# Halved first batch of x on two load queues, split opening products, a reordered last attention step and two store queues in an attention and expert layer kernel

## What was changed

The opening. The two halves of the first batch of x are loaded first, one on SyncE's queue and one on ScalarE's; wq and wk follow, one on each queue, and wv is issued only after the hi half of wq. The statistics, the inverse square root and the shift of the first batch are computed per half. The ones products go from 68 to 52. The wqk product is run as three passes over all its blocks (hi hi, lo hi, hi lo), each with a wait of its own. `T1(0)` stands ahead of the transposes of wv. VectorE, not ScalarE, copies wqk_hi. The first Q product goes to banks 6 and 7 and runs its passes in the order in which the halves arrive.

The last attention step. Its output product goes to banks 4 and 5 and starts with the two passes that need only the hi half of the first two blocks of pT; the router's logits come behind them. The banks of the two early shared expert batches are renamed accordingly. GpSimd's lo half of the last two experts' weights is cut in two: one expert before the inverse square root of the last batch, the other behind three row scatters of the batch before.

The end. The four stores of the last batch alternate between SyncE's and ScalarE's queues.

```diff
-    WARM = 68
+    WARM = 52
...
+        def q_banks(i):
+            return bank[6:8] if isinstance(i, int) and i == 0 else T1_BANKS
...
-            return bank[4:6] if b == EARLY - 1 else bank[6:8]
+            return bank[4:6] if b == 0 else bank[6:8]
...
-                at = [2, 4, 6, 2][FK * b + f]
+                at = [2, 6, 4, 2][FK * b + f]
...
+        def store_last_rows(eng, j):
+            eng.wait_ge(S["last_added"], j + 1)
+            eng.dma_start(out_v[ORDER[B - 1]][:, j * D:(j + 1) * D], res[B - 1][:, j, :]).then_inc(S["out_done"], 16)
+
+        def load_first_half(eng, h, landed):
+            cols = slice(h * NT * D // 2, (h + 1) * NT * D // 2)
+            eng.dma_start(x[:, 0, :, :].rearrange("p j d -> p (j d)")[:, cols], x_v[0][:, cols]).then_inc(S[landed], 16)
+
         @block.sync
         def _(sp):
-            for h in range(2):
-                cols = slice(h * NT * D // 2, (h + 1) * NT * D // 2)
-                sp.dma_start(x[:, 0, :, :].rearrange("p j d -> p (j d)")[:, cols], x_v[0][:, cols])\
-                    .then_inc(S["x0_in" if h == 0 else "x0b_in"], 16)
+            load_first_half(sp, 0, "x0_in")
+            sp.dma_start(wq[:, :, :], wq_in.rearrange("(k p) e -> p k e", p=P)).then_inc(S["w_in"], 16)
...
-            for j in range(NT):
-                store_last_rows(j)
+            for j in range(0, NT, 2):
+                store_last_rows(sp, j)
...
+                    if c == 3 and isinstance(i, int) and i == B - 2:
+                        lo_of_last_pair(1).then_inc(S["we_l"], 1)
...
+                return g.tensor_tensor(we_lo[:, cols], we_raw[:, cols], we_hi[:, cols].bitcast(F32), ALU.subtract)
...
-                    lo_of_last_pair()
+                    lo_of_last_pair(0)
...
+            hold("pm0_half", 1)
+            g.tensor_tensor(rstd[0][:, 0:NT // 2], var_eps[0][:, 0:NT // 2], minus_half[:, 0:NT // 2], ALU.pow)\
+                .then_inc(S["pm0_half"], 1)
             hold("pm0", 1)
-            g.tensor_tensor(rstd[0][:, :], var_eps[0][:, :], minus_half[:, :], ALU.pow).then_inc(S["pm0"], 2)
+            g.tensor_tensor(rstd[0][:, NT // 2:NT], var_eps[0][:, NT // 2:NT], minus_half[:, NT // 2:NT], ALU.pow)\
+                .then_inc(S["pm0"], 2)
...
-            a.dma_start(wq[:, :, :], wq_in.rearrange("(k p) e -> p k e", p=P)).then_inc(S["w_in"], 16)
+            load_first_half(act, 1, "x0b_in")
             a.dma_start(wk[:, :, :], wk_in.rearrange("(k p) e -> p k e", p=P)).then_inc(S["wk_in"], 16)
-            a.dma_start(wv[:, :, :], wv_in.rearrange("(k p) e -> p k e", p=P)).then_inc(S["wv_in"], 16)
             act.wait_ge(S["w_in"], 16)
             hi(wq_hi[:, :, :], wq[:, :, :], "wqk_raw_hi")
+            a.dma_start(wv[:, :, :], wv_in.rearrange("(k p) e -> p k e", p=P)).then_inc(S["wv_in"], 16)
             act.wait_ge(S["wk_in"], 16)
             hi(wk_hi[:, :, :], wk[:, :, :], "wqk_raw_hi")
-            act.wait_ge(S["ln0"], 1)
+            act.wait_ge(S["ln0_half"], 1)
             for j in range(NT // 2):
                 last = a.activation(xn[:, j, :], x[:, 0, j, :], ACT.Identity, bias=shift[0][:, j:j + 1],
                                     scale=rstd[0][:, j:j + 1])
             last.then_inc(S["xn_ready"], 1)
-            act.wait_ge(S["wqk_done"], 1)
-            hi(wqk_hi[:, :, :].rearrange("p k d -> p (k d)"), bank[0][:, :], "wqk_h")
             xT(0)
             act.wait_ge(S["wvT_done"], 1)
-            hi(wvT_hi[:, :, :].rearrange("p k d -> p (k d)"), bank[1][:, :], "wqk_h")
+            hi(wvT_hi[:, :, :].rearrange("p k d -> p (k d)"), bank[1][:, :], "wvT_h")
...
+            for j in range(1, NT, 2):
+                store_last_rows(act, j)
...
+                at = 6 if below(i, B - 1) else 4
...
-            stats(0, 0)
-            hold("mv0", 1)
-            v_.tensor_scalar(var_eps[0][:, :], mean_var[0][:, :, 1], EPS, None, ALU.add).then_inc(S["pm0"], 1)
+            first, second = range(0, NT // 2), range(NT // 2, NT)
+
+            def stats_of_half(half, landed, bn, mv, pm):
+                dve.wait_ge(S[landed], 16)
+                for j in half:
+                    last = v_.bn_stats(stat[0][:, j, :], x[:, 0, j, :])
+                last.then_inc(S[bn], 1)
+                hold(bn, 1)
+                for j in half:
+                    last = v_.bn_aggr(mean_var[0][:, j, :], stat[0][:, j, :])
+                last.then_inc(S[mv], 1)
+                hold(mv, 1)
+                v_.tensor_scalar(var_eps[0][:, half.start:half.stop], mean_var[0][:, half.start:half.stop, 1], EPS, None,
+                                 ALU.add).then_inc(S[pm], 1)
+
+            def shift_of_half(half, ln):
+                cols = slice(half.start, half.stop)
+                v_.scalar_tensor_tensor(shift[0][:, cols], mean_var[0][:, cols, 0], -1.0, rstd[0][:, cols], ALU.mult,
+                                        ALU.mult).then_inc(S[ln], 1)
+
+            stats_of_half(first, "x0_in", "bn0_half", "mv0_half", "pm0_half")
+            stats_of_half(second, "x0b_in", "bn0", "mv0", "pm0")
             dve.wait_ge(S["wqk_raw_hi"], 1)
             lo(wq_lo[:, :, :], wq[:, :, :], wq_hi[:, :, :], "wqk_raw_lo")
+            dve.wait_ge(S["pm0_half"], 2)
+            shift_of_half(first, "ln0_half")
             dve.wait_ge(S["wqk_raw_hi"], 2)
             lo(wk_lo[:, :, :], wk[:, :, :], wk_hi[:, :, :], "wqk_raw_lo")
             dve.wait_ge(S["pm0"], 3)
-            v_.scalar_tensor_tensor(shift[0][:, :], mean_var[0][:, :, 0], -1.0, rstd[0][:, :], ALU.mult, ALU.mult)\
-                .then_inc(S["ln0"], 1)
+            shift_of_half(second, "ln0")
             hold("ln0", 1)
-            for j in range(NT // 2, NT):
+            for j in second:
                 last = v_.tensor_scalar(xn[:, j, :], x[:, 0, j, :], rstd[0][:, j:j + 1], shift[0][:, j:j + 1],
                                         ALU.mult, ALU.add)
             last.then_inc(S["xn0_half"], 1)
-            dve.wait_ge(S["wqk_h"], 1)
+            dve.wait_ge(S["wqk_done"], 1)
+            v_.tensor_copy(wqk_hi[:, :, :].rearrange("p k d -> p (k d)"), bank[0][:, :]).then_inc(S["wqk_h"], 1)
+            hold("wqk_h", 1)
...
+            def wqk_pass(l, r, start=False, stop=False):
+                for m in range(DK):
+                    for k in range(DK):
+                        last = t_.matmul(bank[0][:, m * D:(m + 1) * D], l[:, k, m * P:(m + 1) * P], r[:, k, :],
+                                         start=(start and m == 0 and k == 0), stop=(stop and m == DK - 1 and k == DK - 1),
+                                         skip_group_check=True)
+                return last
+
+            def first_Q():
+
+                for k in range(DK):
+                    pe.wait_ge(S["xh"], k + 1)
+                    if k == 0:
+                        pe.wait_ge(S["wqk_h"], 1)
+                    for m in range(DK):
+                        t_.matmul(q_banks(0)[m][:, :], wqk_hi[:, k, m * P:(m + 1) * P], xT_hi[:, k, :], start=(k == 0),
+                                  stop=False)
+                pe.wait_ge(S["wqk_l"], 1)
+                for k in range(DK):
+                    for m in range(DK):
+                        t_.matmul(q_banks(0)[m][:, :], wqk_lo[:, k, m * P:(m + 1) * P], xT_hi[:, k, :], start=False,
+                                  stop=False)
+                for m in range(DK):
+                    for k in range(DK):
+                        pe.wait_ge(S["xl"], k + 1)
+                        last = t_.matmul(q_banks(0)[m][:, :], wqk_hi[:, k, m * P:(m + 1) * P], xT_lo[:, k, :],
+                                         start=False, stop=(k == DK - 1))
+                    last.then_inc(S["q_done"], 1)
+
             pe.wait_ge(S["pool_step"], 3)
             for n in range(WARM):
                 t_.matmul(bank[7][:, 0:P], ones[:, :], ones[:, :], start=True, stop=True)
+            pe.wait_ge(S["wqk_raw_hi"], 2)
+            wqk_pass(wq_hi, wk_hi, start=True)
+            pe.wait_ge(S["wqk_raw_lo"], 1)
+            wqk_pass(wq_lo, wk_hi)
             pe.wait_ge(S["wqk_raw_lo"], 2)
-            for m in range(DK):
-                cols = slice(m * P, (m + 1) * P)
-                last = product(bank[0][:, m * D:(m + 1) * D],
-                               [(wq_hi[:, k, cols], wq_lo[:, k, cols], wk_hi[:, k, :], wk_lo[:, k, :])
-                                for k in range(DK)])
-            last.then_inc(S["wqk_done"], 1)
+            wqk_pass(wq_hi, wk_lo, stop=True).then_inc(S["wqk_done"], 1)
             pe.wait_ge(S["consts"], 4)
+            pe.wait_ge(S["xn0_half"], 1)
+            T1(0)
             pe.wait_ge(S["wv_in"], 16)
             for k in range(DK):
                 for c in range(DK):
                     last = t_.transpose(bank[1][:, k * D + c * P:k * D + (c + 1) * P], wv[:, c, k * P:(k + 1) * P],
                                         ident[:, :])
             last.then_inc(S["wvT_done"], 1)
```

(84 more changed lines are left out.)

## The computation

```python
x = x + attn(layernorm(x), Wq, Wk, Wv)     # softmax(q k^T) / 16 @ v, one head, 512 tokens of a batch
xf = layernorm(x)
probs = softmax(xf @ Wr); topk_p, topk_i = top_k(probs, 2)
shared = silu(xf @ Sg) * (xf @ Su) @ Sd
routed = sum over the 2 experts e of a token: p_e * (silu(xf @ Wg[e]) * (xf @ Wu[e])) @ Wd[e]
x = x + routed + shared
```

## The kernel as it stood

| what | value |
|---|---|
| median of 3 runs | 379.1 us (378.7 to 379.35) |
| profiled execution, its own time | 378.77 us |
| its span | 377.0 us |
| mean granted TensorE clock | 0.997 |
| TensorE products (PE) | 367.0 us busy, 97% of the span |
| VectorE (DVE) | 266.6 us, 71% |
| ScalarE (ACT) | 224.4 us, 60% |
| GpSimd (POOL) | 225.4 us, 60% |
| the chain that ended last | PE 89%, DVE 6%, ACT 1%, issue 1%, DMA 1% |

### One profiled run, no edit

The page is one execution under the profiler, slowest core; times in us unless marked ns, Lnnn a source line. Parts: engine busy times, 40 slices in busy tenths (PEclk is TensorE's granted clock), DMA queues, the critical chain, the costliest instruction groups (busy, mean ns, idle before and its releaser), DMA issues.

```text
span 377.0 us, 8724 instructions
## 1 busy us (share of the span) xinstructions
PE 367.0 (97%) x2688; PEld 337.0 (89%) x2689; DVE 266.6 (71%) x771; ACT 224.4 (60%) x466; POOL 225.4 (60%) x253
## 2 busy tenths in 40 slices
PE   8899999999999999999899999999999999999994
PEld 8789888898988889898778999999999999888884
DVE  4678697978979788876686965565565555347995
ACT  3683966839385693936555466766766766432230
POOL 3101515667667666755777656776676767719672
PEclk9999999999999999999999999999999999999998
DMA  8997991450716235673669679855655675769994
GB/s 260 393 296 212 290 394 75 158 210 28 294 45 265 98 140 224 248 287 101 242 198 329 207 250 288 268 169 180 185 164 178 207 231 201 281 237 417 414 391 172
DMA packets 44561, 86.93 MB, mean 231 GB/s; under 512 B 6633, under 2 KB 31342, under 8 KB 42736
## 3 DMA queue, kind: packets, MB, share of 16 engines
q1 hardware_dynamic: 36720, 68.28, 53.2%
q0 software_dynamic: 6864, 16.93, 11.9%
q10 hardware_dynamic: 944, 1.32, 1.1%
HBM read 48.19 MB, written 42.40 MB: 240 GB/s over the span
## 4 chain that ended last, share of the span: by engine, by line
PE 89%; DVE 6%; ACT 1%; issue 1%; DMA 1%; DVEq 0%; SPq 0%
PE bank L1286 72%; PE bank L1515 4%; PE bank L1293 3%; PE bank L1403 3%; PE bank L1541 2%; DMA x<-in_L_attn_x 1%; PE bank L1333 1%; PE bank L1335 1%; PE bank L1343 1%; DVE res_early L1246 1%; DVE cxT_lo L885 1%; DVE res_early L1105 1%; DVE res_late L1246 0%; PE bank L1355 0%; DVE pT_lo L885 0%
## 5 line engine op out<-in xcount | busy, mean ns | idle before, releaser
L642 POOL DMA_INDIRECT y_by_token<-cy,dest x79 | 77.8, 985 | 34.1 <-issue 18.7
L600 POOL DMA_INDIRECT rows_by_expert<-xn,slot x64 | 62.7, 980 | 22.9 <-issue 19.8
L679 ACT ACTIVATE xn<-x,shift,rstd 128x256 f32 (+1 forms) x58 | 30.2, 591 | 38.1 <-POOL shift L583 38.1
L1286 PE MATMUL bank<-we_hi,cxT_hi 128*128 (+1 forms) x158 | 46.2, 292 | 0.3 <-DVE cxT_lo L885 0.3
L1286 PE MATMUL bank<-we_hi,cxT_lo 128*128 (+1 forms) x158 | 44.5, 281 | 0.0
L1286 PE MATMUL bank<-we_lo,cxT_hi 128*128 (+1 forms) x158 | 44.4, 281 | 0.0
L1286 PE MATMUL bank<-v_hi,pT_hi 128*128 128x256 f32 x128 | 36.9, 288 | 0.0
L1286 PE MATMUL bank<-v_lo,pT_hi 128*128 128x256 f32 x128 | 36.2, 283 | 0.0
L1286 PE MATMUL bank<-v_hi,pT_lo 128*128 128x256 f32 x128 | 36.1, 282 | 0.0
L575 POOL TENSOR_SCALAR var_eps<-mean_var 128x4 f32<-128x4 f32 x14 | 3.2, 228 | 53.0 <-DVE mean_var L907 52.7
L885 DVE TENSOR_TENSOR chT_lo<-bank,chT_hi 128x512 fp32r<-128x512 f32 (+1 forms) x20 | 13.7, 684 | 27.9 <-ACT chT_hi L663 27.9
(11 more groups left out here) (244 smaller groups left out, 1201.5 us busy)
## 6 DMA issues: line engine op xcount, KB each, us to landing
cx<-rows_by_expert SPq DMA_DIRECT2D x80, 130.0 KB
y<-y_by_token SPq DMA_DIRECT2D x16, 512.0 KB, 10.9
we_hi_dram<-we_hi_part SPq DMA_DIRECT2D x7, 768.0 KB, 4.8
x_dram<-x SPq DMA_DIRECT2D x8, 512.0 KB, 2.8
x<-in_L_attn_x SPq DMA_DIRECT2D x7, 512.0 KB, 7.4
x2T_dram<-x2T_a SPq DMA_DIRECT2D x3, 1024.0 KB
we_hi<-we_hi_dram SPq DMA_DIRECT2D x1, 3072.0 KB, 10.9
rows_by_expert<-pads SPq DMA_DIRECT2D x1, 2080.0 KB
```

The costliest lines, as they stand in the source:

```text
L600: g.indirect_dma_start(rows_by_expert, bass.IndirectOffsetOnAxis(ap=slot[par][:, c:c + 1], axis=0), xn2[par][:, c % NT, :], None).then_inc ...
L642: g.indirect_dma_start(y_by_token, bass.IndirectOffsetOnAxis(ap=dest[m][:, s:s + 1], axis=0), cy[m % 2][:, s, :], None, bounds_check=2 * T ...
L679: last = a.activation(dst[:, j, 0:D], src, ACT.Identity, bias=shift[k][:, j:j + 1], scale=rstd[k][:, j:j + 1])
L1286: last = t_.matmul(dst, l, r, start=(n == 0), stop=(n == 3 * len(terms) - 1))
```

## Expected

TensorE was taken to bound the kernel almost everywhere, except for waits in three places. 2.0 + 1.2 + 0.7 = 3.9 us less gave 375.2 us, the likeliest case; the strongest way to the other side gave 382.2 us.

## On the chip

The edit hardly moved the run time (-0.46%).

| | before | changed |
|---|---|---|
| median | 378.81 us (378.67 to 379.35) | 377.5 us; 377.03 us (376.21 to 378.38) without the execution of 449.56 us |
| ratio to before, 95% interval | | 0.9954 [0.9936, 0.9971] |
| profiled execution, its span | 378.77 us, 377.0 us | 378.38 us, 376.6 us |

One execution of the changed kernel was disturbed, 449.56 us at a granted clock of 0.755; the median of 377.5 us still counts it, while 377.03 us, the ratio and all that follows go by the other four. By these the change wins 1.8 us (1.3 by 377.5) where 3.9 were forecast. The four lie 2.2 us apart, the runs of the kernel before 0.7 us. The profiled run of the changed kernel is the slowest of the four, so it shows the loss at its largest. The page after: its span, its busy times and the shares of the chain.

A forecast was written before the change was run, and what follows sets the result against it.

The forecast's parts named there:

- the opening: From the start to the first scores: both halves of x ahead start the scores about 2.0 us earlier.
- the last attention step: 16 output products fill TensorE's 1.72 us wait for x2T, outputs end about 1.4 us earlier; counted as 1.2 us.
- the stores: At the end: with four stores on two queues instead of one, the last is issued about 0.7 us earlier.
- what is won there is passed on: Between the three changed places TensorE runs without long waits, so their gains, 3.9 us in sum, reach the end.
- a fall of the clock in the opening: Other side: late wk and fewer ones idle TensorE; products before the scores, about 7 us, take up to twice as long: 382.2 us.
- an earlier issue of the last store ends the program earlier: At the end: the last store's issue about 0.7 us earlier on two queues was counted in full as time won.
- the statistics of the second half: In the opening: with both halves of x loaded ahead, the statistics are done some 0.6 us earlier.
- the wqk product: In the opening: finished about 1.3 us earlier, since only its last third waits for wk_lo.
- Q: In the opening: Q(0) starts on hi halves near 9.8 us instead of at 12.08 us.
- The ones: In the opening: the 52 ones products end near 6.4 us, by 16 fewer at the mean of 93 ns.

## Afterwards

### Why the prediction was wrong

The forecast was 3.9 us less, 375.2 us, from three terms: 2.0 us in the opening, 1.2 us around the last attention step, 0.7 us at the stores, all passed on to the end. Measured was 377.03 us as the median of four runs, 1.8 us less (377.5 us, 1.3 less, with a fifth). The same program run again gave 376.37 us, 2.5 us less.

The main causes are two steps that failed, with about half of the missing 2.1 us each. With GpSimd's additions cut to 8 of 1024 columns in both kernels, the times were 378.2 us (before) and 375.41 us (changed), 2.79 us apart: 1.1 us of the forecast was never won, most of it at the stores. With the additions whole, 1.0 us of the 2.79 was lost as well, 0.3 us in the repetition.

**The first cause: what was won is in part lost again in the last stage, where VectorE and GpSimd add fp32 rows in SBUF at the same time.** The step that failed is "what is won there is passed on". In the profiled run of the changed kernel, the slowest of the four, the lead was 2.74 us in the last quad of expert tiles and 0.09 us when the last output group started. VectorE's fifth addition of expert rows met GpSimd's sum. Before the change VectorE began 0.45 us ahead of it and took 1.22 us. In the changed kernel's first profile it began 0.02 us behind and took 3.45 us, until 1.08 us after GpSimd's sum had ended. In another profile of the same program VectorE began 0.15 us ahead, took 1.21 us, and the span was 374.5 instead of 376.6 us. The sixth addition met the sum or GpSimd's addition after it in all three profiles and took 2.45, 2.82 and 2.69 us instead of 1.22, so the kernel before paid there too. All in all the full additions cost the kernel before 0.7 us (378.91 - 378.2) and the changed one 1.6 us (377.03 - 375.41), or 1.0 us in the repetition. The Trainium skill, SBUF — State Buffer, section "Who interferes with whom", says that a VectorE instruction with two SBUF inputs contends with a GpSimd instruction that reads SBUF, that the ports they share are an exclusive lock, and that the order of issue decides who blocks. The trace agrees: 1.08 us after GpSimd's end is about the 1.21 us that the addition takes alone.

**A second price of the same wait.** After waiting 2.86 us TensorE started the last output group at full clock, and the granted clock then fell to 0.50, the level of 1.2 GHz, for the stretch from 371 to 373 us. The group took 4.53 us of busy time instead of 3.09 in the kernel before. After a wait of 1.33 us, with VectorE put first at the fifth addition, the clock stayed at 1.00 and the group took 3.09 us. Not all of this price reached the end, since the last stores were under way by then. The prediction looked for a fall of the clock in the opening, where it stayed at 1.00.

**The second cause, the stores: 0.7 us forecast, none found.** The step that failed is that an earlier issue of the last store ends the program earlier. With GpSimd's additions cut, so that nothing else was in the way, 3.45 us passed from the last addition to the end of the span with one store queue and 3.45 us with two. The last issue did come earlier, 0.46 us behind the last addition's end instead of 1.38, but issue was not what the end waited for. The 512 KB store of the batch before and the four of 128 KB, 1 MB, were under way together, and for 2 us, from about 0.3 us behind the last addition on, the DMA engines were busy 0.97 of the time with one queue and 1.00 with two, at 349 and 347 GB/s. The two queues were not tried without the rest of the change.

**The opening: 2.0 us forecast, 1.59 measured** (17.77 - 16.18 us, the start of the scores), 1.74 in the repetition's profile and 1.36 with the cut additions (16.36 against 17.72 us). The first half of x landed at 4.13 us instead of 3.83, and the statistics of the second half ended at 6.17 us instead of 5.99, where 0.6 us earlier was forecast. So the wqk product ended 0.84 us earlier (8.86 against 9.70 us) and not 1.3, and Q began at 10.40 us, where 9.8 was expected. The mechanism was right: the hi halves start Q, and T1 no longer waits for wv. The ones ended at 6.20 us; the forecast of 6.4 was a slip, as 16 fewer at 93 ns from 7.66 us on give 6.2.

**The last attention step: 1.2 us forecast, 1.16 measured** (2.75 us of lead at the transposes of xn less 1.59 from the opening). The first output products fill the wait, and the inverse square root no longer stands behind the long lo half.

With the measured terms, and nothing lost, the sum would have been 2.75 us, 376.1 us, close to the 2.79 us between the kernels with the cut additions. Not settled is why the meeting moved. Counted from the same place in the last quad, GpSimd's sum began after 46.75 us before the change and 46.71 after it, VectorE's fifth addition after 46.30 and 46.73: VectorE came later. Its first two additions, which also meet GpSimd, took 6.48 us together instead of 5.63. GpSimd's second sum began 2.55 us after its first in the three profiles of the kernel before and its variants and 3.2 to 4.0 us after it in the five of the changed kernel and its variants, since its rows landed later. That this delay made VectorE late was not shown, and what delays these loads was not tried. A remedy was not found either. With VectorE put first at the fifth addition alone the kernel took 376.74 us, as the sixth then waited. With VectorE first at the fifth, sixth and seventh it took 379.45 us, as the last rows waited for GpSimd.

### What to carry to other kernels

A lead won early is worth only what the last stage lets through: read there which additions of VectorE and GpSimd overlap, and by how little one of them comes first. Where a margin is below half a microsecond, take more than one profile of the same program, since here one that lost the meeting and one that won it differ by 2.1 us, about as much as the whole change wins. Before a second queue is added for the last stores, look whether the DMA engines are already busy behind the last addition.

### What the runs showed of the hardware that was not expected

The span ended 7.40 to 7.47 us after GpSimd's last instruction in five profiles: last instruction at 369.57 us and end at 377.0 in the kernel before, 367.03 and 374.5 in the changed kernel's repetition, 367.76 and 375.2 with VectorE first at the fifth addition, 370.00 and 377.4, and 372.89 and 380.3 with VectorE first throughout, in the changed kernel and the kernel before. In the latter two the DMA engines had moved their last bytes some 4 us before the end, in the other three a little over 1 us before it, so that the stores may have set the end there. Where GpSimd ended early (361.65 us with its additions cut, span 374.1) something else set the end, by the busy DMA engines the stores. So a late GpSimd instruction can hold the end of the program without any row of the profile saying so; what the engine does in these 7.4 us was not found.
